# A retention result kept by channels, a group norm in pairs of batches, and head norm, gate and projection in one block

## What was changed

The first retention's `keep` writes OUT by channels, and its `turn` and `put` fall away; the second retention keeps them. Group norm drops its copy, its first turn and the copy after that, and projects straight from OUT, with three buffers in PSUM; its operations on columns act on two batches each, in an order written out by hand, and the moments and the last turn of one pair are put between those of the other. In the RWKV sublayer the stage `ro` and the function behind it fall away: head norm, gate, turn, projection and add are one block, unrolled over four batches. There the affine form of the norm is joined with the gate: GpSimd makes G times ln_b and G times ln_w first (`prepare`), then gates the first three batches; VectorE gates the last. The copy of OUT ahead of the turn is gone.

Lines taken away in the long functions are left out here (they stand above); the first part of the diff, which only deletes `add_projected` and `Source`, is left out too, and so are lists of semaphores.

```diff
@@ -1544,7 +1476,7 @@
             loop_ahead(act, lambda s, u: nm.scalar(act, s, u), body)
-def retention(nc, env, st, QK, KT, V, OUT, mask, key_decay, query_decay, state_decay):
+def retention(nc, env, st, QK, KT, V, OUT, mask, key_decay, query_decay, state_decay, by_tokens):
@@ -1596,7 +1528,8 @@
             def keep(m):
                 n, u, b = place(m)
                 act.wait_ge(o_ready, m + 1)
-                act.activation(outT[:, u, :], psO[:, u, 0:P], ACT.Copy).then_inc(outT_ready, 1)
+                dst = outT[:, u, :] if by_tokens else OUT[:, n, :]
+                act.activation(dst, psO[:, u, 0:P], ACT.Copy).then_inc(outT_ready, 1)
             def put(m):
                 n, u, b = place(m)
@@ -1610,11 +1543,12 @@
                 take_last(m)
                 if m >= 1:
                     keep(m - 1)
-                if m >= 3:
+                if m >= 3 and by_tokens:
                     put(m - 3)
             keep(STEPS - 1)
-            for m in range(STEPS - 3, STEPS):
-                put(m)
+            if by_tokens:
+                for m in range(STEPS - 3, STEPS):
+                    put(m)
         @block.gpsimd
         def _(pool):
@@ -1694,9 +1628,10 @@
                         ins = pe.matmul(psO[cols, u, 0:P], vx[:, u, l, cols], sm[:, u, g * LOCAL + l, :],
                                         start=False, stop=(l == LOCAL - 1))
                 ins.then_inc(o_ready, 1)
-                if m >= 1:
+                if m >= 1 and by_tokens:
                     turn(m - 1)
-            turn(STEPS - 1)
+            if by_tokens:
+                turn(STEPS - 1)
         @block.vector
         def _(dve):
@@ -1746,112 +1681,143 @@
                     dve.wait_ge(bias_done, 2)
         OUT = sw.sb("OUT", [P, B * TILES, D])
         with Stage(nc, "br") as st:
...
+            retention(nc, env, st, QK, KT, V, OUT, mask[:], key_decay[:], query_decay[:], cols[:, 6:7], by_tokens=False)
         with Stage(nc, "bo") as st:
             group_norm_out(nc, env, st, OUT, W["Wo"], cols)
 def group_norm_out(nc, env, st, OUT, wo, cols):
...
+    SETS = 2
+    yT = st.sb("yT", [P, B, T])
+    stats = st.sb("stats", [P, B, 2, 6])
+    mv = st.sb("mv", [P, B, 2])
     avg = st.sb("avg", [P, P])
...
+    work = st.sb("work", [P, 8, B])
+    psY = st.ps("psY", [P, 3, T])
     psM = st.ps("psM", [P, 2, 512])
...
+    pair = lambda k, n: work[:, k, 2 * n:2 * n + 2]
+    back = lambda s: psY[:, (s + 1) % 3, :]
     with nc.Block() as block:
         @block.scalar
         def _(act):
...
+            def biased(s):
                 act.wait_ge(y_ready, s + 1)
...
+                act.activation(yT[:, s, :], psY[:, s % 3, :], ACT.Identity, bias=cols[:, 2:3]).then_inc(yT_ready, 1)
+            def affine(s):
+                act.wait_ge(yT_ready, s + 1)
+                act.wait_ge(moments_ready, s + 1)
+                act.wait_ge(affine_ready, s // 2 + 1)
+                act.activation(yT[:, s, :], yT[:, s, :], ACT.Identity, bias=work[:, 5, s:s + 1],
+                               scale=work[:, 4, s:s + 1]).then_inc(z_ready, 1)
+            for s in range(B):
+                biased(s)
+            for s in range(B):
+                affine(s)
         @block.tensor
         def _(pe):
+            def project(s):
+                if s >= 3:
+                    pe.wait_ge(yT_ready, s - 2)
+                for k in range(2):
+                    src = OUT[:, s * TILES + 4 * k:s * TILES + 4 * k + 4, :].rearrange("p j t -> p (j t)")
+                    ins = pe.matmul(psY[:, s % 3, k * 512:(k + 1) * 512], wo[:], src, start=True, stop=True)
+                ins.then_inc(y_ready, 1)
+            def mean(n):
+                pe.wait_ge(moments_ready, 2 * n + 2)
+                pe.matmul(psM[:, 0, 2 * n:2 * n + 2], avg[:], mv[:, 2 * n:2 * n + 2, 0], start=True, stop=True).then_inc(mean_ready, 1)
+            def variance(n):
+                pe.wait_ge(dev_ready, n + 1)
+                pe.matmul(psM[:, 1, 2 * n:2 * n + 2], avg[:], pair(2, n), start=True, stop=True).then_inc(var_ready, 1)
+            def turn_back(s):
+                pe.wait_ge(z_ready, s + 1)
+                if s < B - 1:
+                    pe.wait_ge(yT_ready, (2, 3, 4)[s])
+                else:
+                    pe.wait_ge(added, 1)
+                for j in range(TILES):
+                    ins = pe.transpose(back(s)[:, j * P:(j + 1) * P], yT[:, s, j * P:(j + 1) * P], env.ident[:])
+                ins.then_inc(t2_ready, 1)
+            for s in range(B):
+                project(s)
             pe.wait_ge(made, 1)
...
+            mean(0)
+            variance(0)
+            turn_back(0)
+            mean(1)
+            turn_back(1)
+            variance(1)
+            turn_back(2)
+            turn_back(3)
         @block.gpsimd
         def _(pool):
...
+            for n in range(SETS):
+                pool.wait_ge(ve_ready, n + 1)
+                pool.tensor_tensor(pair(6, n), pair(3, n), env.minus_half[:, 0:2], ALU.pow).then_inc(rstd_ready, 1)
         @block.vector
         def _(dve):
...
             ch = Chain(dve, own)
...
+            def moments(s):
                 dve.wait_ge(yT_ready, s + 1)
                 for k in range(2):
...
+                    ins = dve.bn_stats(stats[:, s, k, :], yT[:, s, k * 512:(k + 1) * 512])
+                ins.then_inc(stats_ready, 1)
+                dve.wait_ge(stats_ready, s + 1)
+                dve.bn_aggr(mv[:, s, :], stats[:, s].rearrange("p k n -> p (k n)")).then_inc(moments_ready, 1)
+            def deviations(n):
+                dve.wait_ge(moments_ready, 2 * n + 2)
+                dve.wait_ge(mean_ready, n + 1)
+                ch(dve.tensor_copy(pair(0, n), psM[:, 0, 2 * n:2 * n + 2]))
+                ch(dve.tensor_tensor(pair(1, n), mv[:, 2 * n:2 * n + 2, 0], pair(0, n), ALU.subtract))
+                ch(dve.tensor_tensor(pair(1, n), pair(1, n), pair(1, n), ALU.mult))
+                dve.tensor_tensor(pair(2, n), pair(1, n), mv[:, 2 * n:2 * n + 2, 1], ALU.add).then_inc(dev_ready, 1)
+            def variances(n):
+                dve.wait_ge(var_ready, n + 1)
+                dve.tensor_scalar(pair(3, n), psM[:, 1, 2 * n:2 * n + 2], LN_EPS, None, ALU.add).then_inc(ve_ready, 1)
+            def affine(n):
+                dve.wait_ge(rstd_ready, n + 1)
+                ch(dve.tensor_scalar(pair(4, n), pair(6, n), cols[:, 3:4], None, ALU.mult))
+                ch(dve.tensor_tensor(pair(7, n), pair(0, n), pair(4, n), ALU.mult))
+                ch(dve.tensor_scalar(pair(7, n), pair(7, n), cols[:, 4:5], None, ALU.subtract))
+                dve.tensor_scalar(pair(5, n), pair(7, n), -1.0, None, ALU.mult).then_inc(affine_ready, 1)
+            def add(s):
                 dve.wait_ge(t2_ready, s + 1)
                 xb = batch(env.X, s)
...
+                dve.tensor_tensor(xb, back(s).rearrange("p (j d) -> p j d", d=D), xb, ALU.add).then_inc(added, 1)
+            dve.tensor_scalar(avg[:], env.blk2[:], 1.0 / HD, None, ALU.mult).then_inc(made, 1)
+            moments(0)
+            moments(1)
+            deviations(0)
+            variances(0)
+            moments(2)
+            affine(0)
+            moments(3)
+            add(0)
+            deviations(1)
+            variances(1)
+            add(1)
+            affine(1)
+            add(2)
+            add(3)
 def steps_ahead(eng, ahead, body):
@@ -2579,71 +2545,159 @@
         OUT = sw.sb("OUT", [P, B * TILES, D])
         with Stage(nc, "rr") as st:
             retention(nc, env, st, QK, KT, V, OUT, mask[:], key_decay[:].rearrange("p h d -> p (h d)"),
...
+                      query_decay[:], hc[:, 1:2], by_tokens=True)
         with Stage(nc, "rn") as st:
...
+            head_norm_gate(nc, env, st, OUT, G, ln_w, ln_b, W["WoT"])
+def head_norm_gate(nc, env, st, OUT, G, ln_w, ln_b, wo):
     N = TILES * H
...
+    BY_POOL = B - 1
+    y = st.sb("y", [P, B, N, HD])
     sq = st.sb("sq", [P, 2, N, HD])
...
+    shift = st.sb("shift", [P, B * TILES, D])
+    s1, s2, root = st.sb("s1", [P, B, N]), st.sb("s2", [P, B, N]), st.sb("root", [P, B, N])
+    aT = st.sb("aT", [P, 2, T])
+    psT = st.ps("psT", [P, 2, T])
+    psY = st.ps("psY", [P, 2, T])
...
+    tiles = lambda x, s: x[:, s * TILES:(s + 1) * TILES, :]
+    normed = lambda s: y[:, s].rearrange("p (j h) d -> p j (h d)", h=H)
+    wide = lambda v: v[:].unsqueeze(1).broadcast_to([P, TILES, D])
     with nc.Block() as block:
         @block.vector
         def _(dve):
...
             ch = Chain(dve, own)
...
+            def center(s):
+                o = tiles(OUT, s).rearrange("p j (h d) -> p (j h) d", d=HD)
+                ch(dve.tensor_reduce(s1[:, s, :], o, AX.X, ALU.add))
+                ch(dve.tensor_scalar(s1[:, s, :], s1[:, s, :], 1.0 / HD, None, ALU.mult))
+                dve.tensor_tensor(y[:, s], o, s1[:, s, :].unsqueeze(2).broadcast_to([P, N, HD]), ALU.subtract).then_inc(y_ready, 1)
+            def variance(s):
```

(166 more changed lines are left out.)

55 lines of the change are left out of this document (2 added, 53 removed).

## The computation

```python
# third: _L0_attn_b_ref
        scores = jnp.einsum('bhid,bhjd->bhij', q, k) * mask
        out = jnp.einsum('bhij,bhjd->bhid', scores, v)
        out = out.transpose(0, 2, 1, 3).reshape(B, S, D)
        out = out @ Wo + bo
        y = out.transpose(0, 2, 1)
        yg = y.reshape(B, H, hd, S)
        mu = yg.mean(axis=(2, 3), keepdims=True)
        var = yg.var(axis=(2, 3), keepdims=True)
        yn = (yg - mu) / jnp.sqrt(var + EPS)
        yn = yn.reshape(B, D, S) * gamma[None, :, None] + beta[None, :, None]
        return yn.transpose(0, 2, 1)
# seventh: _L1_attn_b_ref, after its scan; g = gelu(xg @ Wg.T)
            mean = y.mean(axis=-1, keepdims=True)
            var = y.var(axis=-1, keepdims=True)
            yn = (y - mean) / jnp.sqrt(var + EPS)
            yn = yn * ln_w.reshape(1, 1, H, N) + ln_b.reshape(1, 1, H, N)
            yn = yn.reshape(Bv, Tv, C)
            out = yn * g @ Wo.T
            return out
```

## Baseline

| | before |
|---|---|
| median of 3 runs | 2851.04 us (2850.29 to 2851.9) |
| profiled execution | 2860.6 us, its span 2858.8 us |
| PE, DVE, ACT, POOL busy | 69%, 61%, 44%, 31% of the span |
| retention `br`, first to last write of OUT | 1376.3 to 1462.8 us |
| group norm `bo`, first copy to the last add's end | 1464.48 to 1520.67 us |
| head norm and gate `rn` | 2718.43 to 2772.20 us |
| copy, turn, projection, add `ro` | 2773.86 to 2796.51 us |
| ACT copy of 128x1024 from PSUM, and its affine form | 1.02 us, 1.24 us |
| projection of one batch in `bo` (PE) | 1.98 to 3.78 us |
| turn of one batch (PE, 8 transposes) | 1.04 to 1.97 us |
| DVE 128x1024: reduce over heads, or add to x | 1.22 us |

### Profiler output for the unedited kernel

One profiled execution on the slowest core, in us unless ns is written; L12 is line 12 of the kernel. 1 busy time (PEld: TensorE's weight loads), 2 busy tenths in 40 slices (PEclk: granted clock), 3 DMA queues, 4 the chain that ended last, 5 costly groups with the idle time before them and its releaser, 6 DMA issues. The chain is left out here.

```text
span 2858.8 us, 38901 instructions
## 1 busy us (share of the span) xinstructions
PE 1963.5 (69%) x13752; PEld 928.5 (32%) x13752; DVE 1740.2 (61%) x3232; ACT 1248.4 (44%) x2471; POOL 881.8 (31%) x1122
## 2 busy tenths in 40 slices
PE   0249999999998507884974068832199999558913
PEld 0222222222221505763543057721022222335613
DVE  2658999999993493123743921246877688354853
ACT  0115888888887003332641033321046567214720
POOL 0100000000000106881841068823065453123942
PEclk9779999999999558997985589966599899768956
DMA  4251222222210232330002023324012122000001
GB/s 135 89 142 29 65 58 50 66 58 53 70 50 24 62 90 34 57 40 19 2 2 59 1 34 56 41 78 144 1 38 72 47 72 65 20 1 1 3 0 30
DMA packets 136173, 139.80 MB, mean 49 GB/s; under 512 B 25296, under 2 KB 90960, under 8 KB 135984
## 3 DMA queue, kind: packets, MB, share of 16 engines
q1 hardware_dynamic: 107248, 118.04, 14.8%
q0 software_dynamic: 28736, 19.30, 5.0%
HBM read 69.01 MB, written 67.73 MB: 48 GB/s over the span
## 5 line engine op out<-in xcount | busy, mean ns | idle before, releaser
L631 DVE TENSOR_REDUCE aa_partial<-aa_psA 128x1 f32<-128x1024 f32 x512 | 601.7, 1218 | 70.3 <-PE aa_psA L563 70.3
L674 ACT ACTIVATE aa_e<-aa_psS 128x512 f32<-128x512 f32 x1024 | 553.7, 597 | 184.1 <-PE aa_psS L580 183.0
L580 PE MATMUL aa_psS<-aa_qt,aa_kt 98*128 98x512 bf16 x1024 | 315.8, 385 | 3.9 <-ACT aa_e L674 3.9
L593 PE MATMUL aa_psO<-aa_e,aa_vh 128*32 128x512 f32 x2048 | 273.6, 606 | 0.5 <-ACT aa_ot L680 0.4
L2350 DVE TENSOR_REDUCE ca_partial<-ca_psA 128x2 f32<-128x784 f32 x256 | 240.3, 970 | 49.5 <-PE ca_psA L2215 44.4
L2407 ACT ACTIVATE ca_e<-ca_psS 128x512 f32<-128x512 f32 x384 | 204.9, 599 | 87.9 <-PE ca_psS L2232 87.6
L2155 POOL DMA_INDIRECT ca_g<-c_records,ca_idxT x192 | 182.2, 949 | 147.9 <-DVE ca_idxT L2345 76.8
L536 POOL COPY aa_vh<-aw_vtok 128x144 f32<-128x144 f32 x32 | 10.1, 319 | 677.9 <-PE aa_psO L593 677.8
L561 PE MATMUL aa_psA<-aa_kt,aa_qt 48*128 48x512 bf16 x512 | 160.3, 386 | 5.5 <-DVE aa_partial L631 5.5
L563 PE MATMUL aa_psA<-aa_kb,aa_qb 48*128 48x512 bf16 x512 | 160.3, 386 | 0.0
L580 PEld LDWEIGHTS aa_psS<-aa_qt,aa_kt 98*128 98x128 bf16 x1024 | 61.9, 97 | 287.2 <-ACT aa_e L674 255.0
(11 more groups left out here) (502 smaller groups left out, 3935.2 us busy)
## 6 DMA issues: line engine op xcount, KB each, us to landing
aa_qt<-a_q_parts SPq DMA_DIRECT2D x32, 384.0 KB
a_sums<-aa_ot SPq DMA_DIRECT2D x32, 256.0 KB, 2.1
c_sums<-ca_ot SPq DMA_DIRECT2D x32, 256.0 KB, 2.0
c_records<-cq_rec SPq DMA_DIRECT2D x4, 1600.0 KB, 6.7
a_q_parts<-ar_part SPq DMA_DIRECT2D x24, 256.0 KB
a_q_parts<-aq_part SPq DMA_DIRECT2D x24, 256.0 KB, 3.2
a_k_parts<-aq_part SPq DMA_DIRECT2D x24, 256.0 KB, 3.4
aa_kt<-a_k_parts SPq DMA_DIRECT2D x64, 96.0 KB
```

The costliest lines, as they stand in the source:

```text
L580: pe.matmul(psS[:, n % 3, :], kt[0:FULL_ROWS, u, r, t * P:(t + 1) * P], qt[0:FULL_ROWS, u, r, q * 512:(q + 1) * 512], start=True, stop=Tru ...
L593: ins = pe.matmul(psO[at:at + 32, :], vh[:, p % 2, TILES * r + t, :], e[:, (n + 2 * r + q) % RING, :], start=(t == 0), stop=(t == TILES - 1))
L631: dve.tensor_reduce(partial[:, p % 2, m:m + 1], psA[:, use % 2, :], AX.X, ALU.max, negate=True).then_inc(a_taken, 1)
L674: act.activation(e[:, n % RING, :], psS[:, n % 3, :], ACT.Exp).then_inc(e_ready, 1)
```

## Measured

Change in run time: -1.6%.

The changed kernel takes 2805.01 us (median of 4 runs, 2798.85 to 2813.09) against 2851.47 us before (2850.29 to 2853.43): a ratio of 0.9838 with a 95% interval of 0.9809 to 0.9868, so 38 to 54 us less by the interval, 46.5 us by the medians. Its profiled execution took 2798.85 us, with a span of 2796.9 us.

The account below looks back on a forecast made before the run. TensorE and GpSimd were taken to pace the first retention, latency of cross-engine chains to bind group norm and head norm. Savings 4 + 24 + 16 = 44 us gave 2807 us, between 2796 and 2819; faster by over 0.2% at 0.96.

Parts of the forecast that it names:

- The three terms of the forecast: First retention 4 us, group norm 24 us and head norm 16 us saved; all three stretches stand between barriers.
- Group norm, forecast 24 us: Copy, turn and second copy go from each batch, one chain serves two batches; end 32 us after start, against 55.5.
- the four projections: In group norm: the four projections take some 13 us at the low clock, with the first chain behind them.
- The RWKV output side, forecast 16 us: Head norm: one barrier and four copies go, three batches' projections hide behind later norms; 16 us less.
- the way from the first reduce to the last add: Head norm through projection, playing VectorE's and GpSimd's queues against each other: 62 us, against 78 before.
- VectorE and GpSimd exclude one another: In the head norm, VectorE keeps waiting for GpSimd's 2.34 us products, now 14 instead of 12, 4 at the start.
- The strongest way to a slower end: Head norm: VectorE's 34 short operations each wait out a 2.34 us product, 80 us; about 2863 us; slower 0.02.
- The first retention, forecast 4 us: Without the turn the next matmul moves up 0.17 us, 5.4 over 32 steps; GpSimd follows closely, so 4 with last put.
- the other half of the forecast: First retention: TensorE, together with GpSimd, sets the pace.

## Looking back

### Why the prediction was right, and where a term was off

**The cause.** The kernel became 46.5 us faster by the medians (2851.47 to 2805.01 us) because two stretches between barriers became shorter. Group norm went from 57.9 to 28.6 us: it lost its copies and first turn, and the rest of its work was put beside its chains of small operations. The output side of the RWKV sublayer went from 80.2 to 60.0 us: turn and projection now run beside the norm and not behind a barrier. With the RWKV side put back alone the kernel took 2822.47 us, and group norm's stretch stayed at 28.7 us: the two add up. By the traces the whole change is 51.6 us, within the interval of the timed ratio (38 to 54 us).

The three terms of the forecast, 4, 24 and 16 us, measured 2.2, 29.2 and 20.2. That the forecast of 2807 us lies within 2 us of the median is in part luck: one term was too large, two were too small, and the medians lie 5 us closer together than the traces' stretches.

**Group norm, forecast 24 us, got 29.2.** The mechanism was right: the copies and the first turn fall away, and chains of small operations overlap with other work. Without copy, turn and copy but in the old order, the stretch took 44.7 us; with the new order but one batch in each chain, 31.0; with pairs, 28.6. So 13.1 us come from the direct projection, 13.7 from projections and moments ahead in an order written out, and only 2.4 from serving two batches with one chain. The term that was mis-sized is the four projections: 13 us at the low clock in the forecast (four times the 3.78 us of the table of before would be 15), 8.7 us in the trace, since the granted clock was 0.52 only in the first 3.4 us of them and, with TensorE busy without a break, 1.00 in the other 5.3. That is 4.3 of the 5.2 us.

**The RWKV output side, forecast 16 us, got 20.2.** The forecast counted on hiding the projections of the first three batches, and that is what the trace shows: behind VectorE's last operation of the norm and gate 5.6 us remain, where 24.3 us of barrier, copies, turns and projections followed before. That alone is 18.7 us. With the gate in its old form inside the fused block the stretch took 60.2 us: the new form of the gate gained nothing. The term that was mis-sized is the way from the first reduce to the last add, played through to 62 us; it measured 58.3.

**VectorE and GpSimd exclude one another, as the forecast said.** Part of the possible gain went there: norm and gate still take 52.7 us from first reduce to last gate, against 53.8 before. With GpSimd's eight preparing products left out, though VectorE needs their results only much later, the stretch fell by 11.2 us to 48.8, and VectorE's busy time for the same 50 instructions from 55.1 to 42.5 us. The strongest way to a slower end, each of 34 operations of VectorE waiting out a whole product, did not come about. Without the 8 reduces, 4 reciprocals and 4 adds, which took their usual time throughout, 34 operations are left; 14 of them were lengthened, by 19.3 us in all and not by 80, because a wait occurs only while GpSimd has a product in hand, and GpSimd was busy 35.6 of the 58.4 us.

**The first retention, forecast 4 us, got 2.2, and its reason was wrong.** The forecast took the 0.17 us between the turn and the next matmul as saved in each of 32 steps, and GpSimd as next in line. The 31 steps went from 91.6 to 90.6 us only; about 0.9 us of the rest is the last turn and copy at the end. Two things failed. The matmul behind the turn is now followed after 0.32 us where it was 0.22, so only 0.07 of the 0.17 us left TensorE's queue, and in every second step the score matmuls that follow took 1.21 us in place of 1.15, which gives most of that back. And GpSimd does not set the pace: with 0.65 us of its work a step left out, the steps still took 90.5 us and its waiting grew from 5.8 to 23.5 us.

What does set the pace stays open. TensorE's records leave next to no gap (busy 86.5 of 87.0 us between 1372 and 1459 us, all 87.0 before), so the other half of the forecast, that TensorE's queue sets it, is not refuted. That queue alone would give back 0.07 us in each of 31 steps, 2.2 us, and 1.0 was measured; so part of TensorE's busy time looks like waiting. The one buffer of scores fits: the same eight matmuls take 1.21 and 1.50 us in alternate steps at a granted clock of 1.00, and those begun at 1428.33 started while VectorE's masks (1426.76 to 1428.65) still read the scores before. A second buffer of scores was not tried, so this is read from the trace and not shown; that GpSimd is not the limit is shown.

### What to carry to other kernels

Where a stage's engines wait for one another, join it with the next stage and put the next batch's independent work ahead of the chain: that gave some 32 of the 51.6 us here (13.7 in group norm, 18.7 behind the RWKV norm). Dropping two copies and a turn for each batch gave 13.1, and trimming the chain itself 2.4. Price work moved to GpSimd by what VectorE loses beside it, even if its result is needed only later. An instruction taken out of a busy engine's queue need not be worth its length: 0.17 us a step became 0.03 here (1.0 us over 31 steps). Before counting the saving, look at how the instruction behind it is spaced without it, and whether the engine then waits for another one.

### What was not expected of the hardware

A turn of 128x128 in a stream of TensorE's small matmuls cost 0.07 us of that stream, not the 0.17 between its start and the next: the matmul behind it took over the rest. Why the following matmul is spaced at 0.32 us without the turn and 0.22 with it is left open. And with TensorE busy 49 of 50 us the granted clock was nevertheless 0.82 to 0.94 over 100 us in one execution and 1.00 there in seven others, and that sublayer took 602 us in the first and 589 to 593 in the others. That is more than several of the effects studied here; why the clock fell is left open.
